# Attention stage of a two-layer graph network: two PSUM banks for values, one for scores, and output hops one step further apart

## The edit

`sv` becomes two banks that alternate by unit, and the scores of a batch have one bank where they had two. So TensorE may write values of unit n when the product of unit n - 2 is taken (it was n - 1), and it may begin a batch of scores only when ScalarE has taken those of the batch just before. TensorE's `out_rows` goes from LAG + 1 to LAG + 2, and all that follows it (bias, moments, root, shifts, norm, scatter) is one step later too; `weigh` stays at LAG + 1. VectorE's wait for the constants moves from the head of its program to the first use.

```diff
--- before.py
+++ after.py
@@ -1262,8 +1262,8 @@
 
         turned = bank("turned", [P, 512])
         qk = [bank(f"qk{q}", [P, 512]) for q in range(2)]
-        batch_scores = [bank(f"scores{q}", [P, 512]) for q in range(2)]
-        sv = bank("sv", [P, 512])
+        batch_scores = bank("scores", [P, 512])
+        sv = [bank(f"sv{q}", [P, 512]) for q in range(2)]
         rows = bank("rows", [P, 512])
         links = bank("links", [P, 4, 2 * BG])
 
@@ -1397,7 +1397,7 @@
                         bounds_check=N - 1, oob_is_err=False,
                     ).then_inc(scattered[q], 16)
 
-            straight(UNITS, [(scatter, LAG + 5), (gather, -2)])
+            straight(UNITS, [(scatter, LAG + 6), (gather, -2)])
             for q in range(RING):
                 pool.wait_ge(scattered[q], 32 * uses(q))
 
@@ -1431,11 +1431,11 @@
                 pe.wait_ge(consts_in, 16)
                 pe.wait_ge(eT_ready, n + 1)
                 if n % BG == 0:
-                    reuse(pe, sc_ready, b - 1)
-                nc.tensor.matmul(batch_scores[b % 2][0:BP, 0:ET], window(C_BIAS, ED, k), eT[q][:, :],
+                    reuse(pe, sc_ready, b)
+                nc.tensor.matmul(batch_scores[0:BP, 0:ET], window(C_BIAS, ED, k), eT[q][:, :],
                                  start=(n % BG == 0), stop=False, skip_group_check=True)
                 pe.wait_ge(prod_ready, n + 1)
-                nc.tensor.matmul(batch_scores[b % 2][0:BP, 0:ET], window(C_HEADS, P, k), prod[q % 2][:, :],
+                nc.tensor.matmul(batch_scores[0:BP, 0:ET], window(C_HEADS, P, k), prod[q % 2][:, :],
                                  start=False, stop=(n % BG == BG - 1), skip_group_check=True
                                  ).then_inc(sc_done, 1)
 
@@ -1462,10 +1462,10 @@
             def weights_and_values(n, q):
 
                 b, k = n // BG, group_of(n)
-                reuse(pe, va_ready, n)
-                nc.tensor.matmul(sv[:, ET:2 * ET], m.Wv[:, :], edges_of(n), start=True, stop=True)
+                reuse(pe, va_ready, n - 1)
+                nc.tensor.matmul(sv[q % 2][:, ET:2 * ET], m.Wv[:, :], edges_of(n), start=True, stop=True)
                 pe.wait_ge(al_ready, b + 1)
-                nc.tensor.matmul(sv[:, 0:ET], pick[:, k, :], al[b % 2][:, :], start=True, stop=True
+                nc.tensor.matmul(sv[q % 2][:, 0:ET], pick[:, k, :], al[b % 2][:, :], start=True, stop=True
                                  ).then_inc(sv_done, 1)
 
             def out_rows(n, q):
@@ -1479,7 +1479,7 @@
                                             start=False, stop=True)
                 last.then_inc(o_done, 1)
 
-            straight(UNITS, [(turn, 0), (project, 1), (out_rows, LAG + 1), (scores, 2), (at_end(tops_up), 4),
+            straight(UNITS, [(turn, 0), (project, 1), (out_rows, LAG + 2), (scores, 2), (at_end(tops_up), 4),
                              (at_end(tops_down), 5), (at_end(sums_up), 7), (at_end(sums_down), 8),
                              (weights_and_values, LAG)])
 
@@ -1503,13 +1503,13 @@
             def take_values(n, q):
                 act.wait_ge(sv_done, n + 1)
                 reuse(act, va_ready, n - 1)
-                nc.scalar.activation(v[q % 2][:, :], sv[:, ET:2 * ET], ACT.Identity, bias=m.bqkv[:, 2:3]
+                nc.scalar.activation(v[q % 2][:, :], sv[q % 2][:, ET:2 * ET], ACT.Identity, bias=m.bqkv[:, 2:3]
                                      ).then_inc(v_ready, 1)
 
             def take_scores(b):
                 act.wait_ge(sc_done, BG * (b + 1))
                 reuse(act, arg_ready, b)
-                nc.scalar.activation(sc[:, :], batch_scores[b % 2][0:BP, 0:ET], ACT.Identity, bias=m.bb[:, 0:1]
+                nc.scalar.activation(sc[:, :], batch_scores[0:BP, 0:ET], ACT.Identity, bias=m.bb[:, 0:1]
                                      ).then_inc(sc_ready, 1)
 
             def exps(b):
@@ -1533,7 +1533,7 @@
                                                 bias=shift[q][:, j:j + 1], scale=rstd[q][:, j:j + 1])
                 last.then_inc(fin_ready, 1)
 
-            straight(UNITS, [(norm, LAG + 4), (take_turned, 0), (root, LAG + 3), (at_end(exps), 6),
+            straight(UNITS, [(norm, LAG + 5), (take_turned, 0), (root, LAG + 4), (at_end(exps), 6),
                              (take_queries, 1), (at_end(take_scores), 2), (take_values, LAG)])
 
         @block.vector
@@ -1542,7 +1542,6 @@
             nc.vector.memset(top[0][:, BG:BG + 1], 0.0).then_inc(init, 1)
             nc.vector.memset(total[0][:, BG:BG + 1], 1.0).then_inc(init, 1)
             dve.wait_ge(init, 2)
-            dve.wait_ge(consts_in, 16)
 
             def spread_features(n, q):
 
@@ -1578,6 +1577,7 @@
                 nc.vector.tensor_tensor_scan(mx[:, 0:ET][:, ::-1], pen[:, ::-1], sc[:, ::-1], -FAR,
                                              ALU.add, ALU.max).then_inc(local_ready, 1)
                 dve.wait_ge(thru_ready, b + 1)
+                dve.wait_ge(consts_in, 16)
                 nc.vector.tensor_scalar(ends[:, 1, :], group, thru[:, 0:1], None, ALU.mult)
                 dve.wait_ge(local_ready, b + 1)
                 nc.vector.tensor_scalar(ends[:, 0, :], group, mx[:, 0:1], None, ALU.mult).then_inc(top_ends, 1)
@@ -1654,7 +1654,7 @@
             def weigh(n, q):
                 dve.wait_ge(v_ready, n + 1)
                 reuse(dve, o_done, n - 1)
-                nc.vector.tensor_tensor(va[q % 2][:, :], sv[:, 0:ET], v[q % 2][:, :], ALU.mult
+                nc.vector.tensor_tensor(va[q % 2][:, :], sv[q % 2][:, 0:ET], v[q % 2][:, :], ALU.mult
                                         ).then_inc(va_ready, 1)
 
             def add_bias(n, q):
@@ -1682,11 +1682,11 @@
                                                in1=rstd[q][:, :], op0=ALU.mult, op1=ALU.mult
                                                ).then_inc(shift_ready, 1)
 
-            straight(UNITS, [(add_bias, LAG + 2), (weigh, LAG + 1), (moments, LAG + 2), (spread_features, -1),
-                             (gather_moments, LAG + 2), (products, 1), (at_end(bounds), 2), (at_end(local_tops), 3),
+            straight(UNITS, [(add_bias, LAG + 3), (weigh, LAG + 1), (moments, LAG + 3), (spread_features, -1),
+                             (gather_moments, LAG + 3), (products, 1), (at_end(bounds), 2), (at_end(local_tops), 3),
                              (at_end(tops), 4), (at_end(totals), 7), (at_end(maxima), 5),
                              (at_end(exponents), 5), (at_end(partial_sums), 6), (at_end(sums), 8),
-                             (at_end(weights), 8), (shifts, LAG + 3)])
+                             (at_end(weights), 8), (shifts, LAG + 4)])
 
 
 def program(nc, a, out):
```

## The program it belongs to

```python
def _L1_gnn_ref(V, E, edge_index, Wq, bq, Wk, bk, Wv, bv, Wb, bb, Wo, bo):
    src, dest = (edge_index[0], edge_index[1])
    Q = (V[src] @ Wq + bq).reshape(-1, H, HD)
    K = (V[dest] @ Wk + bk).reshape(-1, H, HD)
    Vv = (V[dest] @ Wv + bv).reshape(-1, H, HD)
    bias = E @ Wb + bb
    scores = jnp.einsum('ehd,ehd->eh', Q, K) / np.float32(np.sqrt(HD)) + bias
    m = jax.ops.segment_max(scores, dest, num_segments=N)
    ex = jnp.exp(scores - m[dest])
    den = jax.ops.segment_sum(ex, dest, num_segments=N)
    alpha = ex / den[dest]
    Hagg = jax.ops.segment_sum(alpha[..., None] * Vv, dest, num_segments=N)
    O = Hagg.reshape(N, H * HD) @ Wo + bo
    return O
...
x = _layernorm(x + _L1_gnn_ref(x, edge_attr_64, edge_index, ...), axis=-1)
```

## Where the time went without the edit

| | |
|---|---|
| median of three runs | 2192.46 us (2186.35 to 2199.11) |
| the profiled execution | 2188.06 us, span 2186.4 us |
| PE busy over the span | 1849.5 us, 85% |
| POOL busy over the span | 1576.4 us, 72% |
| first gather of the attention stage starts | 1627.42 us |
| first scatter starts | 1711.40 us |
| last scatter starts | 2175.43 us |
| one gather / one scatter on POOL, mean | 1013 ns / 1016 ns |
| 1620 to 1730 us: PE busy, granted clock | 97.20 us, 0.91 |
| 1730 to 2050 us: PE busy, POOL busy, granted clock | 283.01 us, 246.50 us, 0.99 |
| 2090 to 2186 us: PE busy, POOL busy, granted clock | 50.05 us, 49.19 us, 0.85 |

### One profiled run, no edit

How to read it: one execution, slowest core, us unless ns; L and a number is a source line. 1 busy time by engine, 2 the same in 40 slices (tenths; PEclk the granted TensorE clock), 3 DMA queues, 4 the chain that set the end, 5 groups by cost and what they waited for, 6 DMA issues and landing times. The chain is left out here.

```text
span 2186.4 us, 45767 instructions
## 1 busy us (share of the span) xinstructions
PE 1849.5 (85%) x11647; PEld 1541.7 (71%) x11647; DVE 1505.6 (69%) x5481; ACT 1205.2 (55%) x2859; POOL 1576.4 (72%) x1586
## 2 busy tenths in 40 slices
PE   1999999999999999999576665777759988888874
PEld 1899999999999999999554443555546766666653
DVE  2477777777777777777667775999975656655653
ACT  0556556556556556556366664677754545555443
POOL 2777777777777777777477775777757677777755
PEclk9999999999999999999899998555559999999998
DMA  3555656656655655655467775555553222222200
GB/s 114 162 187 187 207 187 190 207 186 192 203 179 190 206 178 193 205 176 196 137 176 204 206 202 161 145 146 149 146 137 80 55 61 61 61 61 58 54 23 11
DMA packets 347747, 321.22 MB, mean 147 GB/s; under 512 B 79871, under 2 KB 259970, under 8 KB 347268
## 3 DMA queue, kind: packets, MB, share of 16 engines
q1 hardware_dynamic: 293684, 244.75, 34.6%
q0 software_dynamic: 50176, 74.55, 14.0%
q10 hardware_dynamic: 3808, 1.06, 0.2%
HBM read 138.65 MB, written 186.04 MB: 149 GB/s over the span
## 5 line engine op out<-in xcount | busy, mean ns | idle before, releaser
L1049 POOL DMA_INDIRECT gs_l<-y_table,src_row x392 | 394.5, 1006 | 152.9 <-issue 86.2
L1394 POOL DMA_INDIRECT out_dram<-fin_at,final_to x196 | 199.2, 1016 | 90.2 <-issue 51.8
L887 POOL DMA_INDIRECT gs<-in_x_dram,src_idx x196 | 189.7, 968 | 99.5 <-issue 58.8
L1062 PE MATMUL pt_l<-ident,gs_l 128*128 128x128 f32 x392 | 109.1, 371 | 176.1 <-DMA gs_l<-y_table,src_row 176.1
L1384 POOL DMA_INDIRECT gs_at<-x_table,src_row x196 | 198.6, 1013 | 76.9 <-issue 54.6
L907 POOL DMA_INDIRECT src_row<-row_of_node,src_word x196 | 197.7, 1009 | 59.7 <-issue 59.7
L898 POOL DMA_INDIRECT row_of_node<-slot_row,slot_to x196 | 194.6, 993 | 59.8 <-issue 59.5
L891 POOL DMA_INDIRECT gd<-in_x_dram,dst_idx x196 | 188.2, 960 | 59.7 <-issue 59.7
L1062 PEld LDWEIGHTS pt_l<-ident,gs_l 128*128 128x128 f32 x392 | 48.6, 171 | 250.3 <-issue 124.2
L616 PE MATMUL yb<-MG,r 128*128 128x128 f32 x1568 | 191.0, 275 | 0.0
L616 PEld LDWEIGHTS yb<-MG,r 128*128 128x128 f32 x1568 | 186.6, 192 | 2.5
(11 more groups left out here) (210 smaller groups left out, 5404.3 us busy)
## 6 DMA issues: line engine op xcount, KB each, us to landing
x_in<-in_x_dram SPq DMA_DIRECT2D x98, 256.0 KB
y_table<-y1s SPq DMA_DIRECT2D x98, 256.0 KB
y_table<-y2s SPq DMA_DIRECT2D x98, 256.0 KB
x_table<-x1s SPq DMA_DIRECT2D x98, 256.0 KB, 2.1
out_dram<-fins SPq DMA_DIRECT2D x98, 256.0 KB, 3.1
skip_in_l<-skip_rows SPq DMA_DIRECT2D x196, 128.0 KB
dst_wide<-dst_list SPq DMA_DIRECT2D x49, 256.5 KB
y_table<-rows_s SPq DMA_DIRECT2D x98, 128.0 KB
```

Source lines behind the costliest of these rows:

```text
L887: nc.gpsimd.indirect_dma_start(out=gs[h][:, j, :], out_offset=None, in_=a["x"], in_offset=bass.IndirectOffsetOnAxis(ap=m.src_idx[:, col:co ...
L1049: nc.gpsimd.indirect_dma_start(out=gs[q][:, j, :], out_offset=None, in_=src_table, in_offset=bass.IndirectOffsetOnAxis(ap=m.src_row[:, col ...
L1062: last = nc.tensor.transpose(pt[q % 2][:, j * P:(j + 1) * P], gs[q][:, j, :], m.ident[:, :])
L1394: nc.gpsimd.indirect_dma_start(out=out, in_=fin[q][:, j, :], in_offset=None, out_offset=bass.IndirectOffsetOnAxis(ap=m.final_to[:, col:col ...
```

## On the chip

The edit saved 0.74% of the run time.

The kernel with the change takes 2177.26 us (median of five runs, 2171.81 to 2182.53), against 2192.46 us before. The ratio is 0.9926, with a 95% interval of 0.9903 to 0.995. Measured again beside fresh runs of the kernel before, on one chip, it took 2170.32 us against 2187.61 us, ratio 0.9915 (0.9898 to 0.9931). The gain is clear: 15.2 us by the first pair of medians, 17.3 us by the second.

What follows compares the result with a forecast made beforehand. POOL was taken to bound the attention stage's steady part and, after the change, its emptying end too. Sum: 2192.5 - 23.0 (POOL's waits) + 5 (softmax hops) + 1.5 (filling) = 2176 us, range 2165 to 2187 us.

Steps and rivals of the forecast that it cites:

- nothing would change while gathers and scatters both run: Attention stage, 1730 to 2050 us: POOL bounds it with a 5.2 us period, so a second values bank gives nothing.
- POOL's 23.0 us of real waiting at the end: Emptying end of the attention stage: POOL's 29.9 us of waits less 6.9 us of issue, removed except for 5 us.
- the softmax hops of the last batch: Emptying end: hops that lengthen six or so steps, for which 5 us of the 23.0 us are left.
- a ring in which the one bank is free only after the output product: Emptying end: values, copy, multiply, output product, then values again; PE stands 27.7 us and VectorE 23.5 us in it.
- filling would cost about 1.5 us net: Start of the attention stage: one more step takes 4 to 4.5 us, one more gathered unit covers 2.5 us.
- the single scores bank and the moved wait for the constants would touch nothing: Scores bank and wait for the constants: they touch nothing that POOL waits for; no term in the sum.
- POOL's work would stay the same: Whole kernel: POOL's total work is the same; no term in the sum.
- The way to the other side: Emptying end: PE at the lower clock, draining step some 3.4 us, kernel near 2199 us; no chance of its own given.

## Looking back

### Why the prediction was right in its sum and wrong in its cause

The main cause of the measured gain is the place of the output product in TensorE's in-order work, and not the second values bank. Before the change, in each step of the emptying pipeline TensorE had the output product of the last unit in front of the values of the next one, and that product waited for the multiply on VectorE: TensorE stood 27.7 us in 23 such waits, and units came every 3.1 us or slower where POOL needs 2.6 us for two scatters. In the regular steps the 3.11 us are 2.00 us from the start of the values to the end of the multiply and 1.11 us until the product ahead of the next values is out of the way. With the later steps moved back by one and the banks left as they were, the values started every 2.16 us, the attention stage took 540.6 us instead of 559.0 us, and the kernel 0.9934 of its time (0.9911 to 0.9958). With the banks changed and the steps left as they were, it took 558.4 us, ratio 0.9994 (0.9985 to 1.0004), and TensorE waited the same 27.7 us. With those banks and the product moved behind the values in TensorE's list, without any extra step, the ratio was 0.9896 (0.9879 to 0.9912). That order with one bank was not run.

Point by point:

- That nothing would change while gathers and scatters both run, since POOL is the bound there with 1.0 us per transfer and 0.3 us between two: right. POOL's idle time in that part is still only 0.3 us per transfer.
- That POOL's 23.0 us of real waiting at the end would shrink to about 5 us: right in size. The gaps after the last gather sum to 5.1 us. They were put down to the softmax hops of the last batch, the small exchanges between engines that join its sums. Those run until about 2120 us, and no gap over 0.4 us comes after 2125 us; but the longest but one, 1.3 us at 2099.5 us, comes while the last units' scores are still being computed, so the hops are not the cause of all of it. Of the 23.0 us before, 6.5 us stood in the last 12 steps, 0.54 us each, and 16.5 us in the ten gaps ahead of them, from 2091 to 2129 us, where the steps took longer. So the larger part of the fall, 11.4 of 17.9 us, lies in those longer steps, in which the hops ran; they got shorter only where the product no longer stood first (all gaps together 6.4 us with the later steps moved alone, 22.0 us with the banks alone).
- That the cause is a ring in which the one bank is free only after the output product: this step failed. The bank was free when the multiply ended, at the same moment at which the product could start, and the product's own 1.11 us were in the ring only because it stood first. What kept TensorE from the next values was the product ahead of them in its order, with its wait. The chain of hops (values, copy, multiply, product) was read off the waits correctly; which of its links was a buffer and which was only the order of one engine was not asked. A row pointed to it: the wait stood at the product (`rows`), and none stood at the values. As the change held both parts, the sum came out right all the same; a prediction for the banks alone on that reasoning would have been wrong by the whole gain.
- On this the Trainium skill, "PSUM — Partial Sum Buffer", section "Engine vs sequencer instructions", says that matrix products start and complete in program order, while a weight load may overlap products in flight. The trace agrees: with the banks alone the next values product, whose bank had been free since 2141.40 us, started only at 2145.62 us, behind an output product that had waited 1.11 us.
- That filling would cost about 1.5 us net: right in kind, smaller in size. The time from the first gather to the first scatter grew by 3.2 us (83.98 to 87.21 us), where 4 to 4.5 us were taken, and the one more gathered unit put there covers about 2.5 us of it. So 0.7 us net. With the later steps moved and the banks left, the growth was 2.4 us, and nothing was left of it.
- That the single scores bank and the moved wait for the constants would touch nothing: nothing that can be seen. With the banks alone the time to the first scatter was 84.02 us (83.98 us before), and the full change, which has both, is 0.2 to 0.8 us shorter in the stage than the later steps moved alone, though its first scatter comes 0.8 to 0.9 us later (87.21 and 87.11 against 86.35 us); what makes that difference is not shown. The moved wait was not run by itself.
- That POOL's work would stay the same: in number, yes. Its 392 transfers in the stage took 395.8 us in the profiled execution after and 397.7 us before. That 1.9 us was in no term. With it the terms give 0.7 - 17.9 - 1.9 = -19.1 us, beside the 18.6 us that the stage lost. Over all six profiled executions the transfers took 394.2 to 397.7 us, so the 1.9 us is not shown to come from the change.
- The way to the other side was that TensorE would fall to its lower clock (1.2 GHz) in the emptying stretch and the ring would gain nothing. It did not rule there: with the change the granted clock was 1.00 in each fifth of the stretch from 2086 to 2156 us. Before, it fell to the lower level twice, to 0.52 from 2106 to 2108 us and to 0.50 from 2120 to 2126 us, right after TensorE had stood in waits of 2.08 and 3.07 us. A higher clock is not what brought the gain either. From 2086 to 2142 us the kernel with the banks alone and the one with the banks and the other order were granted the same 0.94, and their gaps after the last gather were 22.0 and 4.7 us. The banks alone come first, the banks and the order second:

```profile
2086.00:2142.00 56.00, 36.37 (x192) 27.97 (x192) 32.60 (x133) 25.52 (x77) 29.24 (x30) 0.94 0.06 19
```

```profile
2086.00:2142.00 56.00, 49.53 (x280) 39.77 (x278) 39.79 (x177) 36.55 (x107) 39.36 (x40) 0.94 0.08 24
```

(Stretch, length, then busy us and number of instructions of PE, PEld, DVE, ACT and POOL, granted clock, DMA share, GB/s.) At the same granted clock the profile has 280 products of TensorE with the other order, where it has 192 without. The kernel before was granted 0.91 there, with gaps of 23.0 us; what the lower clock itself added to them was not measured.

- The forecast of 2176 us lay 1 us from the first median and 6 us from the second; as a gain it was 16.5 us, where 15.2 and 17.3 us were measured. The closeness to the first is in part luck, as the stages ahead of the attention stage moved by more than that between executions of one kernel.

### What to carry to other kernels

When a pipeline stage waits for itself through other engines, look at which instruction holds the wait: if the wait stands at an instruction that is merely ahead of the useful one in an in-order engine, another buffer for the useful one changes nothing, and moving the waiting one behind it (or a step later) does. Here the move behind it was measured with two banks, the step later with one and with two. An extra step costs its fill, here 0.7 us or less net of the unit that fits into it; reordering within the step cost no fill, and its stage was 1.6 to 2.2 us shorter than with the change (one profile against two). A stage that is bound by another engine in its steady part can still gain where the pipeline runs empty, so cost the last steps by themselves.

### What the runs showed that was not expected

The attention stage repeats closely and the stages ahead of it do not. Two executions of the same changed kernel had stages of 540.35 and 539.77 us, but began them at 1640.45 and 1628.63 us. The six profiled executions, whose earlier code is the same, began it between 1625.8 and 1640.5 us. That spread of 14.7 us is nearly as large as the gain, so two single spans (2186.4 and 2180.8 us) would have shown a third of it. About 8 us of the difference between the first two executions was there when the second layer began (its first gather started at 1084.9 us before and at 1093.2 us after, and at 1083.4 us in the second execution after). What causes it stays open.
